# Group tables written ahead of the slot load, and the convolution's hats made one layer later, in a six-layer graph network

### Which function is being tuned?

```python
edge_index = jnp.stack([src, dst])
h = relu(layernorm(x));  x = x + gat(h, edge_index, ...)         # layer 0, grouped by src
h = relu(layernorm(x));  x = x + attention(h, ..., edge_index)   # layer 1, grouped by dst
h = relu(layernorm(x));  x = x + sconv3(h, edge_index, edge_attr, ...)  # layers 2, 3, 4, by dst
h = relu(layernorm(x));  x = x + attention4(h, edge_index, ...)  # layer 5, by dst

def basis(edge_attr):            # of the convolutions: linear weights on a 4x4x4 grid
    v = edge_attr * 3
    lo = floor(v); f = v - lo
    idx = clip(lo[:, None, :] + bits, 0, 3)
    w = where(bits == 1, f, 1 - f)
    return prod(w, -1), idx[..., 0] + 4 * idx[..., 1] + 16 * idx[..., 2]
```

### What does the change do?

The part of `prepare` that needs only the flags becomes `prepare_groups` and runs right behind the first sort, ahead of `starts(1)` and layer norm; `share_groups` goes out ahead of `load_groups`. Zero rows behind each table are written at the start. For the second sort, `same1` is stored and loaded (now to 4 partitions instead of 128) and `slots0` is fetched ahead of the wait for the last scatters. The last part of `conv_slots` becomes `conv_hats` and runs behind layer 1's loop; the buffers of layer 1 that lay in `wide` move to `tab`, `conv`, `num1_end`, `wprod[1]` and `comb`.

```diff
-        rest_a = {1: wide[:, 1600:3200]..., 5: num1_end...}
-        oh_a = {l: [wide[:, u * 640:...]...]}
-        away_a = {l: wide[:, 1280:...]...}
-        chosen_a = {l: wide[:, 1920:...]...}
+        rest_a = {1: conv[:, 0:NT * 2 * F]..., 5: num1_end...}
+        oh_of, away_of, chosen_of = {1: tab, 5: wide}, {1: num1_end, 5: wide[:, 1280:]}, {1: wprod[1], 5: wide[:, 1920:]}
...
+        q_tab = {0: wide, 1: comb[:, 2944:2944 + NT * F], 5: wide}
...
-        tabw = {l: sum(64 if m in ATT else 32 for m in range(l + 1)) for l in range(LAYERS)}
+        tabw = {l: sum(32 if m in ATT else 16 for m in range(l + 1)) for l in range(LAYERS)}
+        rests = 1024 // FILLROWS + LAYERS + len(QF)
...
+            for l in range(LAYERS):
+                sp.dma_start(D[f"tab{l}"][NT * P:, :], zero[0:(P if l == 0 else 1), 0:TABF[l]]).then_inc(s_fillr, 16)
+            for l in QF:
+                sp.dma_start(D[f"q{l}"][NT * P:, :], zero[:, 0:QF[l]]).then_inc(s_fillr, 16)
             sp.wait_ge(s_vo, 1)
...
-            sp.wait_ge(s_fillr, 16 * (1024 // FILLROWS))
-            for u in range(2):
-                sp.wait_ge(s_sc[u], (SORTS // 2) * EB * 16)
+            sp.wait_ge(s_fillr, 16 * rests)
             sp.wait_ge(s_flag, NT * 16)
+            sp.dma_start(flg[:, :], D["flags0"].rearrange("(g p) a -> g (p a)", p=P)).then_inc(s_slots, 16)
             def load_groups():
-                sp.dma_start(flg[:, :], D["flags0"].rearrange("(g p) a -> g (p a)", p=P)).then_inc(s_slots, 16)
+                for u in range(2):
+                    sp.wait_ge(s_sc[u], (SORTS // 2) * EB * 16)
...
-                rest_of = D[f"tab{l}"][NT * P:, :]
-                sp.dma_start(rest_of, zero[0:(P if l == 0 else 1), 0:f]).then_inc(s_tabw, 16)
                 if l in QF:
-                    sp.dma_start(D[f"q{l}"][NT * P:, :], zero[:, 0:q]).then_inc(s_tabw, 16)
...
+            share_groups()
             load_groups()
             tables(0)
-            share_groups()
             source_rows()
             sp.wait_ge(s_flag, 2 * NT * 16)
             sp.dma_start(flg[:, :], D["flags1"].rearrange("(g p) a -> g (p a)", p=P)).then_inc(s_slots, 16)
+            sp.wait_ge(s_same, 3)
+            sp.dma_start(D["same1"].rearrange("(g p) -> g p", p=P), same_g[:, :]).then_inc(s_samew, 16)
+            sp.wait_ge(s_samew, 64)
+            sp.dma_start(same[0:H, :], D["same1"].rearrange("(a n) -> a n", a=1).to_broadcast([H, NB])).then_inc(s_samer, 16)
+            sp.wait_ge(s_E, G)
+            sp.dma_start(fill_all[0:G, :], D["slots0"][0:NB * R, :].rearrange("(g c) a -> g (c a)", g=G)).then_inc(s_slots, 16)
             for u in range(2):
                 sp.wait_ge(s_sc[u], (SORTS // 2 + per(u)) * EB * 16)
-            sp.wait_ge(s_same, 3)
-            sp.dma_start(D["same1"]..., same_g[:, :]).then_inc(s_samew, 16)
-            sp.wait_ge(s_E, G)
-            sp.dma_start(fill_all[0:G, :], D["slots0"]...).then_inc(s_slots, 16)
-            sp.wait_ge(s_samew, 64)
-            load_same(1)
...
VectorE:
-            def prepare():
-                dve.wait_ge(s_slots, 32)
+            def prepare_groups():
+                dve.wait_ge(s_slots, 16)
...
+                dve.wait_ge(s_nid, 1)
+            def prepare():
+                dve.wait_ge(s_slots, 32)
...
                 v.tensor_tensor(lo_h[:, :], lo_g[:, :], lo_t[:, :], ALU.subtract).then_inc(s_loh, 1)
+            def conv_hats():
                 mine = idx_c[:, 0:G, R - PEC:]
...
             sort(0)
+            prepare_groups()
             starts(1)
...
                     attention(l)
+                    if l == 1:
+                        conv_hats()
                     attention_nodes(l)
...
TensorE:
             pe.wait_ge(s_rank, EB * SORTS)
+            prepare(0)
             starts(1)
             h_transposed(0)
             node_tables(0)
-            prepare(0)
...
ScalarE:
             attention(0)
-            conv_slots()
             attention_nodes(0)
...
                     attention(l)
+                    if l == 1:
+                        conv_hats()
```

More of the change, by code:

```diff
@@ L263, in build @@
         xparts_a = {l: comb[:, 0:NT * f * 3 // 2].bitcast(BF).rearrange("p (k t f) -> p k t f", k=3, f=f) for l, f in GF.items()}
[L264 to L267, removed]
+        rest_a = {1: conv[:, 0:NT * 2 * F].rearrange("p (t f) -> p t f", f=2 * F), 5: num1_end.rearrange("p (t f) -> p t f", f=F)}
+        oh_of, away_of, chosen_of = {1: tab, 5: wide}, {1: num1_end, 5: wide[:, 1280:]}, {1: wprod[1], 5: wide[:, 1920:]}
+        oh_a = {l: [oh_of[l][:, u * 640:u * 640 + LO * n * 64].bitcast(BF).rearrange("p (k s) -> p k s", k=LO) for u in range(2)] for l, n in ATTC.items()}
+        away_a = {l: away_of[l][:, 0:LO * n * 64].bitcast(HF).rearrange("p (k s) -> p k s", k=LO) for l, n in ATTC.items()}
+        chosen_a = {l: chosen_of[l][:, 0:n * HI * GF[l]].rearrange("p (j a c) -> p j a c", j=n, c=GF[l]) for l, n in ATTC.items()}
+        q_tab = {0: wide, 1: comb[:, 2944:2944 + NT * F], 5: wide}
         spread_a = {l: [bank[(7, 1)[j]][:, 0:HI * GF[l]].rearrange("p (a c) -> p a c", c=GF[l]) if l == 1 else
@@ L438, in tables @@
                 sp.dma_start(D[f"tab{l}"][0:NT * P, :].rearrange("(t p) c -> p t c", p=P), rowsrc).then_inc(s_tabw, 16)
-                rest_of = D[f"tab{l}"][NT * P:, :]
-                sp.dma_start(rest_of, zero[0:(P if l == 0 else 1), 0:f]).then_inc(s_tabw, 16)
                 if l in QF:
                     q = QF[l]
-                    sp.dma_start(D[f"q{l}"][NT * P:, :], zero[:, 0:q]).then_inc(s_tabw, 16)
                     sp.dma_start(D[f"q{l}"][0:NT * P, :].rearrange("(t p) c -> p t c", p=P),
-                                 wide[:, 0:NT * q].rearrange("p (t c) -> p t c", c=q)).then_inc(s_tabw, 16)
+                                 q_tab[l][:, 0:NT * q].rearrange("p (t c) -> p t c", c=q)).then_inc(s_tabw, 16)
             def window_of(g, u, table, width, turn):
@@ L542, in _ @@
             sp.dma_start(flg[:, :], D["flags1"].rearrange("(g p) a -> g (p a)", p=P)).then_inc(s_slots, 16)
+            sp.wait_ge(s_same, 3)
[4 more added lines that the diff above has]
+            sp.dma_start(fill_all[0:G, :], D["slots0"][0:NB * R, :].rearrange("(g c) a -> g (c a)", g=G)).then_inc(s_slots, 16)
             for u in range(2):
                 sp.wait_ge(s_sc[u], (SORTS // 2 + per(u)) * EB * 16)
-            sp.wait_ge(s_same, 3)
-            sp.dma_start(D["same1"].rearrange("(g p) -> g p", p=P), same_g[:, :]).then_inc(s_samew, 16)
-            sp.wait_ge(s_E, G)
-            sp.dma_start(fill_all[0:G, :], D["slots0"][0:NB * R, :].rearrange("(g c) a -> g (c a)", g=G)).then_inc(s_slots, 16)
-            sp.wait_ge(s_samew, 64)
-            load_same(1)
             blocks_out(0)
@@ L629, in _ @@
                 else:
-                    pool.wait_ge(s_fillr, 16 * (1024 // FILLROWS))
+                    pool.wait_ge(s_fillr, 16 * rests)
                     quads(pool, lambda g, u, b, o: scatter(g, u, b))
@@ L939, in layernorm @@
                 cx = tab[:, 0:NT * F].rearrange("p (t f) -> p t f", f=F)
-                sq = wide[:, 0:NT * F].rearrange("p (t f) -> p t f", f=F)
+                sq = num1_end.rearrange("p (t f) -> p t f", f=F)
                 c(v.tensor_reduce(lnm[:, :], x[:, :, :], AX.X, ALU.add))
@@ L960, in node_tables @@
                 tb = tab[:, 0:NT * f].rearrange("p (t c) -> p t c", c=f)
-                qt = wide[:, 0:NT * q].rearrange("p (t c) -> p t c", c=q)
+                qt = q_tab[l][:, 0:NT * q].rearrange("p (t c) -> p t c", c=q)
                 if l == 0:
@@ L1857, in attention, with conv_hats @@
                 outs(G - 1, 0, (G - 1) // 2)
-            def conv_slots():
+            def conv_hats():
                 act.wait_ge(s_clip, 1)
```

### Where does the old version spend its time?

The page is one execution under the profiler, slowest core; times in us unless marked ns, Lnnn a source line. Parts: engine busy times, 40 slices in busy tenths (PEclk is TensorE's granted clock), DMA queues, the critical chain, the costliest instruction groups (busy, mean ns, idle before and its releaser), DMA issues.

```text
span 8151.9 us, 234950 instructions
## 1 busy us (share of the span) xinstructions
PE 6374.6 (78%) x80590; PEld 5465.5 (67%) x80590; DVE 6089.9 (75%) x21048; ACT 3468.9 (43%) x7642; POOL 5196.1 (64%) x5432
## 2 busy tenths in 40 slices
PE   3666766666775885888878999799989999677776
PEld 2566655656664663555547888698878898566665
DVE  9666664555555997888867888688867888599996
ACT  0222222222222332666644555455545555455554
POOL 1777776777774222777756777577757777476664
PEclk9555555565556886898879999899989999788887
DMA  1100002000001221222211111111111111122221
GB/s 56 59 2 2 2 8 30 16 16 16 16 16 48 48 48 51 38 39 38 38 29 29 29 29 29 25 29 29 29 24 31 29 29 29 39 36 36 35 36 33
DMA packets 492317, 244.72 MB, mean 30 GB/s; under 512 B 267390, under 2 KB 476404, under 8 KB 489267
## 3 DMA queue, kind: packets, MB, share of 16 engines
q1 hardware_dynamic: 319064, 151.94, 8.4%
q0 software_dynamic: 173184, 91.94, 8.1%
HBM read 172.69 MB, written 70.71 MB: 30 GB/s over the span
## 4 chain that ended last, share of the span: by engine, by line
PE 28%; DVE 21%; issue 19%; POOL 17%; DMA 7%; ACT 4%; SPq 2%; DVEq 2%; POOLq 0%; ACTq 0%
PE bank L1670 15%; POOL d_sorted L624 8%; POOL d_slots L624 7%; DVE comb L1280 4%; PE bank L1569 4%; PE bank L1535 3%; DMA d_sorted<-row_st,pos_st 3%; DVE comb L1304 2%; ACT wide L1809 2%; DVE window L1321 2%; PE bank L1648 2%; DMA comb<-d_lo_a 2%; DVE conv L1117 2%; POOL comb L659 1%; SPq L449 1%
## 5 line engine op out<-in xcount | busy, mean ns | idle before, releaser
L649 POOL DMA_INDIRECT rows<-d_tab,idx_st x3321 | 3172.2, 955 | 1478.3 <-issue 882.8
L1882 ACT ACTIVATE conv<-bank 128x512 f32<-128x512 f32 x1476 | 1396.0, 1102 | 728.8 <-PE bank L1648 723.5
L1670 PE MATMUL bank<-comb 128*128 128x160 bf16 x16740 | 1231.0, 234 | 101.9 <-DVE comb L1304 68.9
L1670 PEld LDWEIGHTS bank<-comb 128*128 128x128 bf16 x16740 | 1157.6, 98 | 151.5 <-DVE comb L1304 99.8
L624 POOL DMA_INDIRECT d_sorted<-row_st,pos_st x984 | 944.0, 959 | 339.8 <-issue 305.7
L1569 PE MATMUL bank<-comb,wide 128*128 128x320 bf16 (+1 forms) x7440 | 922.9, 288 | 79.4 <-ACT wide L1814 76.7
L624 POOL DMA_INDIRECT d_slots<-pay_st,pos_st x784 | 757.8, 967 | 251.5 <-issue 251.5
L1569 PEld LDWEIGHTS bank<-comb,wide 128*128 128x128 bf16 x7440 | 681.6, 106 | 305.3 <-issue 77.7
L1462 PE MATMUL bank<-conv 128*128 128x25 f32 x3536 | 854.6, 368 | 0.0
L1462 PEld LDWEIGHTS bank<-conv 128*128 128x128 f32 x3536 | 818.1, 301 | 0.0
L1280 DVE TENSOR_SCALAR comb<-comb,colid 128x384 bf16<-128x384 f16 x1860 | 509.4, 337 | 372.1 <-PE bank L1670 365.6
(11 more groups left out here) (328 smaller groups left out, 12091.2 us busy)
## 6 DMA issues: line engine op xcount, KB each, us to landing
rows<-d_tab,idx_st POOLq DMA_INDIRECT x3321
comb<-d_lo SPq DMA_DIRECT2D x372, 96.0 KB
d_sorted<-comb SPq DMA_DIRECT2D x16, 1107.0 KB
rows<-d_sorted SPq DMA_DIRECT2D x123, 144.0 KB, 2.2
d_blk<-conv SPq DMA_DIRECT2D x246, 66.0 KB
comb<-d_lo_a SPq DMA_DIRECT2D x248, 64.0 KB
d_sorted<-row_st,pos_st POOLq DMA_INDIRECT x984, 2.1
d_slots<-pay_st,pos_st POOLq DMA_INDIRECT x784, 2.1
```

Source lines behind the costliest of these rows:

```text
L649: pool.indirect_dma_start(out=rows[b][:, r * f:(r + 1) * f], out_offset=None, in_=D[f"tab{l}"], in_offset=bass.IndirectOffsetOnAxis(ap=idx ...
L1670: last = mm(spread_x[:, j, :, :], oh[:, k, j * P:(j + 1) * P], xparts[:, part, :, :].rearrange("p (a k) f -> p k a f", k=LO)[:, k, :, :], ...
L1882: last = cp(view[:, i, :, :, :], bank[4 + i][:, :].rearrange("p (j b k) -> p j b k", j=R, k=16), ACT.Copy)
```

### How long did it take before?

| | |
|---|---|
| time, median of 3 runs | 8148.0 us (8144.11 to 8153.57) |
| profiled execution: its time, its span | 8153.81 us, 8151.9 us |
| PE busy | 6374.6 us (78%) |
| DVE busy | 6089.9 us (75%) |
| POOL busy | 5196.1 us (64%) |
| ACT busy | 3468.9 us (43%) |
| chain that ended last | PE 28%, DVE 21%, issue 19%, POOL 17%, DMA 7% |

### What did the forecast say?

The change acts at four joints of an 8148 us chain, worth what VectorE, next in line at each, no longer waits: 21 + 25 + 32 - 2 + 5 = 81 us, giving 8067 us, 8 in 10 within 8040 to 8095.

### Faster or slower?

Change in run time: -0.77%.

The changed kernel takes 8084.4 us (median of 4 runs, 8081.2 to 8099.6), the kernel before 8148.2 us on the same chip: a ratio of 0.9923 (95% interval 0.9911 to 0.9934), 63.8 us less. The profiled execution took 8085.65 us, with a span of 8083.8 us, 68.1 us less than the span before.

A forecast was written before the change was run, and what follows sets the result against it.

The forecast's parts named there:

- first four terms: Gains at four joints: 21 us between the sorts, 25 before layer 0's loop, 32 behind it, 2 given back behind layer 1's.
- off layer 0's end: Behind layer 0's loop: without VectorE's hats from 3154.80 to 3192.0, gathers in by 3160, the layer's end comes 32 us earlier.
- Hats hidden in layer 1's wait at a cost of 2 us: Behind layer 1's loop: 37.2 us of hats meet a 35.5 us wait for gathers; about 2 us given back.
- The way to the other side: Hats and earlier transfers collide with layer 1's gathers, or moved tables wait: some 100 us over 123 groups, about 8170; slower 0.03.
- Second sort 21 us earlier: Between the sorts: VectorE's 21.19 us wait for local indices goes; columns start near 1241 instead of 1262.83, gain 21 us.
- Layer 0's loop 25 us earlier: Before layer 0's loop: node marks loaded to four partitions, started before the last scatters land; gain 25 us.
- perhaps 10 us: Before layer 0's loop: row fetches queue behind the 2 MB slot copy for perhaps 10 us, allowed for in the 25 us.
- Zero rows worth 5 us: Five later table stores: zero rows taken out, estimated at 1 us each, 5 us in the sum.
- Layer 1's buffers in new homes at no cost: Layer 1's rehomed buffers: they change no operation's size, so no cost.

### Why was the prediction right in direction and range, and where its steps missed?

The prediction was 8067 us within 8040 to 8095; measured were 8084.4 us. It forecast 81 us of gain: 21 between the sorts, 25 before layer 0's loop, 32 behind it, 2 given back behind layer 1's loop, and 5 for zero rows taken out of the table stores. 63.8 us came in the times, and 60.4 us at the four places that its first four terms name, where it had 76. The three larger misses all made the gain smaller, by about 6, 10 and 5 us, and the range was wide enough to hold them; that the time lies inside it does not confirm the sum.

**Main cause of the outcome.** Three waits on the chain went away or shrank, where the sorts, a loop and its node work join: the second sort starts 15.4 us earlier, layer 0's loop starts 17.3 instead of 42.8 us after the last scatter (25.5 us), and layer 0's node work starts 34.1 instead of 65.6 us after its first gather (31.5 us). Against this the gathers behind layer 1's loop became slower, so that layer 1's node work starts 44.4 instead of 32.4 us after the first of them (12.0 us lost). The balance is 60.4 us. The second and third are shown by putting the old order or the old place back alone, the loss by making VectorE wait; the first is read from the two traces, and no run put the late index tables back.

**The hats (the convolutions' basis functions, made by VectorE) off layer 0's end, forecast 32 us: held.** 31.5 us in the traces. With the hats put back there, the stretch was 65.7 us again instead of 34.1, as before the change.

**Hats hidden in layer 1's wait at a cost of 2 us: this step failed.** It set 37 us of hats against a wait of 35.5 us and took both to run side by side at their own lengths. VectorE's did, GpSimd's did not: the 25 indirect transfers went from a span of 30.0 us to 41.8, one of them from 0.94 to 4.69 us. With VectorE made to wait until the gathers were out, none took more than 0.953 us. The price of the overlap was 12.0 us, not 2, and the whole move was worth 19.5 us, not 30. The way to the other side that the prediction named held such a collision of the hats with gathers, but with a price of 100 us over the layer's 123 groups; it happened in 25 transfers behind the loop.

The Trainium skill, page "SBUF — State Buffer", section "Who interferes with whom", says that VectorE and GpSimd share a pair of SBUF ports under an exclusive lock: a VectorE operation in a two-port mode holds the pair for its whole length, and one with two SBUF inputs contends with a GpSimd instruction that reads SBUF. The trace agrees in both kinds: a one-input operation at double rate (2952 elements a partition in 1.70 us) holds a gather to 2.14 us, and a two-input one (3936 in 4.26 us) holds a gather to 4.69 us. The gathers read their row numbers (`last_i`) from SBUF. The same section of the Trainium skill also reports that a `tensor_tensor` did not stall DMA and gives as the reason, marked as inferred, that it takes only the pair's read interface while descriptor generation needs the write interface; the operation of 4.26 us here is such a `tensor_tensor`, and the gather beside it did stall, so for these indirect transfers the measurement decides. That it is this port, and not another thing shared by the two engines, no run here shows.

**Second sort 21 us earlier: right mechanism, too large.** VectorE's wait of 21.19 us for the local indices went, but the step overlooked what VectorE waits for next: the stores of the two node tables. The query table's landed 17.7 us after its issue, and VectorE sat 7.2 us for it; with a semaphore of its own for that store VectorE's wait vanished and the first scatter came 3.7 us earlier. Then TensorE waited for the first window of the row table, whose store had landed 18.6 us after its issue. 15.4 us is the measured term. Part of it may come from the zero rows, whose stores no longer stand ahead of the query table's (issued 14.6 us behind the row table's before, 9.1 us now); no run separates that.

**Layer 0's loop 25 us earlier: right size, in part by luck.** 25.5 us came. The step named two reasons, a load of the node marks to 4 partitions instead of 128 and its start before the last scatters, and gave neither a share. With the load left at 128 partitions but issued early, the loop started 21.3 us after the last scatter, with it narrow but issued late 35.0 us. With both as before it was 42.8 us, with both changed 17.3. So the order gave 18 to 21 us and the width 4 to 8. The forecast took off "perhaps 10 us" for rows that queue behind the 2 MB slot copy. They took 8.47 us where 2.2 is usual, 6.3 more, and the last scatter, which it did not foresee, landed 5.2 us later than before (7.39 against 2.15 us): together 11.5 us, near the 10, but only in part for the reason given.

**Zero rows worth 5 us: not seen.** From layer 1's table being ready to its first gather it was 9.2 us before (3237.9 to 3247.1) and 8.9 after (3164.3 to 3173.2), and from layer 2's to layer 5's layer norm 2724.0 us and 2723.2. Five kernels with the zero rows out of the way took 2723.9 to 2728.4 us for the latter, so a few us could not be seen there. SyncE has fewer stores to issue, but the store that lands last still ends the wait: the chain had 2.86 us of issuing and 4.26 us of the query store before, and 7.60 us of the query store after.

**Layer 1's buffers in new homes at no cost: held as far as the spread shows.** With the hats back at layer 0 and the buffers still moved, the starts of the gathers behind layer 1's loop spanned 30.0 us, as before the change, and the loop's stretch, 1042.1 us before, was 1036.0 to 1050.8 us in six kernels with the buffers moved.

The traced execution shows 7.7 us more than the balance above. That lies almost all in two long stretches, which differ by up to 15 us between runs of the same instructions; no part of it is credited to the change.

### What carries over to other kernels?

Work moved under another engine's wait is free only if that engine does not wait for a third one which the work slows down: before hiding VectorE work under GpSimd's indirect transfers, look in a trace for one that runs beside such an operation, and count with its length (behind layer 1's loop 1.03 to 4.69 us instead of 0.94 beside the hats). When a wait at a joint is removed, look for the next one that ends there, with its landing and not with its issue. A small load can cost what is ahead of it in its queue: here its place counted for 18 to 21 us, its width for 4 to 8.

### What did the hardware show that was not expected?

- An indirect transfer of GpSimd, 0.94 us alone, took 4.69 us beside one VectorE operation of 4.26 us, while that operation took as long without the transfer beside it.
- A 63 KB load took 28.48 us from issue to landing behind a 2 MB copy issued 1.8 us earlier.
- A scatter issued by GpSimd landed after 7.39 us instead of 2.15 us where that copy had been issued before it, on SyncE's queue; with the copy held back behind the scatters it was 2.15 us again.
- A store of 3200 runs of 16 bytes (51 KB) landed 17.7 us after its issue, the row table's of 3200 runs of 144 bytes (461 KB), issued 9 us ahead of it, 19.4 us after; other transfers were in flight beside both.
